# Gated cross-attention with a top-2 expert layer: experts selected on logits, first normalisation on ScalarE, all low halves of the weights on VectorE

**Profile.** One profiled execution on the slowest core, in us unless ns is written; L12 is line 12 of the kernel. 1 busy time (PEld: TensorE's weight loads), 2 busy tenths in 40 slices (PEclk: granted clock), 3 DMA queues, 4 the chain that ended last, 5 costly groups with the idle time before them and its releaser, 6 DMA issues.

```text
span 463.7 us, 10378 instructions
## 1 busy us (share of the span) xinstructions
PE 368.3 (79%) x3458; PEld 322.9 (70%) x3458; DVE 271.8 (59%) x692; ACT 191.5 (41%) x348; POOL 177.6 (38%) x258
## 2 busy tenths in 40 slices
PE   0634886988788698810799999999999999999990
PEld 0524775877677577710599998999989998877770
DVE  1279876798997998772355555544444455543320
ACT  1355867685676575200333333333333333132210
POOL 7238325445484576375002223333322222241221
PEclk9965959586686669555599999999999999999996
DMA  5997980000021021134302222223333322231201
GB/s 175 317 376 251 364 283 11 13 13 13 12 84 47 0 72 60 46 118 165 94 26 47 47 47 47 47 49 52 56 55 62 49 36 36 36 59 26 24 13 23
DMA packets 31143, 38.84 MB, mean 84 GB/s; under 512 B 3435, under 2 KB 27960, under 8 KB 31096
## 3 DMA queue, kind: packets, MB, share of 16 engines
q1 hardware_dynamic: 22856, 28.38, 19.3%
q0 software_dynamic: 7248, 9.72, 11.7%
q10 hardware_dynamic: 992, 0.09, 0.2%
HBM read 25.28 MB, written 12.90 MB: 82 GB/s over the span
## 4 chain that ended last, share of the span: by engine, by line
PE 59%; DVE 17%; issue 8%; POOL 5%; DMA 4%; ACT 3%; SPq 1%; POOLq 0%; DVEq 0%; ACTq 0%
PE pS L873 24%; PE pP L892 22%; PE pO L732 4%; POOL W L513 3%; DVE mx L1107 2%; DMA prob<-in_v_b 2%; POOL token_rows L485 2%; DVE prob L1114 2%; PE pT L798 2%; DVE qT L1174 1%; ACT W L585 1%; DVE xn L1062 1%; PE pP L723 1%; PE pO L850 1%; PE pO L787 1%
## 5 line engine op out<-in xcount | busy, mean ns | idle before, releaser
L540 POOL DMA_INDIRECT out<-rows,blk_tok x39 | 60.9, 1563 | 179.6 <-ACT rows L661 150.7
L873 PE MATMUL pS<-probT,W 128*128 128x256 f16 (+1 forms) x1104 | 116.3, 261 | 0.0
L873 PEld LDWEIGHTS pS<-probT,W 128*128 x1104 | 98.7, 99 | 14.8 <-issue 0.7
L892 PE MATMUL pP<-W,hidS 128*128 x936 | 105.9, 273 | 3.4 <-issue 2.9
L892 PEld LDWEIGHTS pP<-W,hidS 128*128 128x128 f16 x936 | 90.8, 98 | 15.0 <-issue 4.3
L1266 DVE CAST hidS<-prob 128x512 f16<-128x512 f32 x78 | 33.6, 431 | 96.7 <-PE pP L892 78.6
L513 POOL TENSOR_TENSOR W<-W 128x256 f16<-128x256 f32 x80 | 54.4, 713 | 71.7 <-ACT W L639 71.6
L652 ACT ACTIVATE prob<-pS 128x512 f32<-128x512 f32 x78 | 46.7, 598 | 60.4 <-PE pS L873 60.4
L1268 DVE TENSOR_TENSOR hidS<-prob,hidS 128x512 f16<-128x512 f32 x78 | 54.0, 693 | 2.7
L661 ACT ACTIVATE rows<-pP,blk_w 128x256 f32<-128x256 f32 x39 | 16.8, 472 | 93.2 <-PE pP L892 93.2
L732 PE MATMUL pO<-vbd,probT 128*128 128x51 f32 (+1 forms) x320 | 50.6, 318 | 0.0
(11 more groups left out here) (170 smaller groups left out, 379.7 us busy)
## 6 DMA issues: line engine op xcount, KB each, us to landing
W<-in_w SPq DMA_DIRECT2D x16, 1024.0 KB, 5.9
rows<-token_rows SPq DMA_DIRECT2D x39, 132.5 KB, 2.5
X<-in_x SPq DMA_DIRECT2D x4, 512.0 KB, 10.7
out<-X SPq DMA_DIRECT2D x16, 128.0 KB, 1.7
token_rows<-W SPq DMA_DIRECT2D x8, 132.5 KB, 3.0
out<-rows,blk_tok POOLq DMA_INDIRECT x39, 3.9
token_rows<-rows,sloti POOLq DMA_INDIRECT x32, 2.6
prob<-in_wkT SPq DMA_DIRECT2D x1, 256.0 KB
```

The source lines that it names most:

```text
L540: pool.indirect_dma_start(out=out[:, :], out_offset=bass.IndirectOffsetOnAxis(ap=blk_tok[:, n:n + 1], axis=0), in_=yb[:, i % 2, h, :], in_ ...
L873: mm = pe.matmul(hbank[s % NS][:, m * w:(m + 1) * w], We[:, at(e), k, ws, f * P:(f + 1) * P].rearrange("p o n -> p (o n)"), xT[:, xp, k, : ...
L892: mm = pe.matmul(ybank[i % 2][:, h * D:(h + 1) * D], hidS[:, s % NS, hp, m * w + h * P:m * w + (h + 1) * P], We[:, at(e), 2 + f // (KF // ...
```

**Starting point.**

| | us |
|---|---|
| time, median of 3 runs (lowest to highest) | 461.39 (459.45 to 462.69) |
| profiled execution, its own time | 465.59 |
| its span | 463.7 |
| PE busy | 368.3 (79%) |
| DVE (VectorE) busy | 271.8 (59%) |
| ACT (ScalarE) busy | 191.5 (41%) |
| POOL (GpSimd) busy | 177.6 (38%) |
| PE's wait for the first token rows from HBM, ahead of the expert stage | 19.6 |

**Task.**

```python
def _layernorm(x, axis=-1, eps=1e-05):
    m = jnp.mean(x, axis=axis, keepdims=True)
    v = jnp.var(x, axis=axis, keepdims=True)
    return (x - m) / jnp.sqrt(v + eps)

# attention: q, k, v have biases; 16 heads of 16
scores = jnp.einsum('bhqd,bhkd->bhqk', q, k) / jnp.sqrt(jnp.float32(HD))
scores = jnp.where(mask, -jnp.inf, scores)
probs = jax.nn.softmax(scores, axis=-1)
ctx = jnp.einsum('bhqk,bhkd->bhqd', probs, v)

# experts: E = 8, D = 256, F = 1024
gate_logits = jnp.einsum('bnd,de->bne', x, gate_w)
gate_probs = jax.nn.softmax(gate_logits, axis=-1)
top_k_probs, top_k_idx = jax.lax.top_k(gate_probs, 2)
top_k_weights = top_k_probs / jnp.sum(top_k_probs, axis=-1, keepdims=True)
comb = jnp.sum(jax.nn.one_hot(top_k_idx, E, dtype=x.dtype) * top_k_weights[..., None], axis=2)
h = jax.nn.gelu(jnp.einsum('bnd,edf->benf', x, w1))
expert_out = jnp.einsum('benf,efd->bend', h, w2)
output = jnp.einsum('bne,bend->bnd', comb, expert_out)

x = x + jnp.tanh(g_xattn[0]) * attention(_layernorm(x), ctx_1024, mask, ...)
x = x + jnp.tanh(g_ffn[0]) * experts(_layernorm(x), gate_w, w1, w2)
```

**Modification.**

1. Experts are selected on the logits themselves: the largest is found, masked out by adding -1e30, and the next largest found. The two shares come from one exponential of the gap (second less first): 1/(1+odds) and odds/(1+odds). Routing of a group of four tiles begins at the end of step 4g+8 rather than in 4g+9; its ranks, slots and first scatters move one step ahead with it, and the shares are worked out by a function of their own, after the ranks were asked for.
2. The first normalisation moves from VectorE to ScalarE, as x * rstd + shift; GpSimd makes the shift, -mean * rstd. ScalarE does it for tile s+1 at the end of step s.
3. VectorE makes both low halves of every step from the unscaled chunk; ScalarE's scaling pass and GpSimd's subtraction go.

```diff
...
 
 
             for s in range(NT + 2 * UNROLL):
-                step(s, s % UNROLL, s // UNROLL - 2 if s > 2 * UNROLL and s % UNROLL > 0 else None)
+                step(s, s % UNROLL, s // UNROLL - 2 if s >= 2 * UNROLL else None)
 
         def live(t):
             return not isinstance(t, int) or 0 <= t < NT
...
                 pool.tensor_scalar(ve1[:, q], mv1[:, q, 1], EPS, None, ALU.add).then_inc(ve1_done, 1)
                 pool.wait_ge(ve1_done, c + 1)
                 pool.tensor_tensor(rstd1[:, q], ve1[:, q], neghalf[:, q], ALU.pow).then_inc(rstd1_done, 1)
+                pool.tensor_scalar(nmean1[:, q], mv1[:, q, 0], -1.0, None, ALU.mult).then_inc(nmean1_done, 1)
+                pool.wait_ge(rstd1_done, c + 1)
+                pool.wait_ge(nmean1_done, c + 1)
+                pool.tensor_tensor(shift1[:, q], nmean1[:, q], rstd1[:, q], ALU.mult).then_inc(shift1_done, 1)
 
             inverse_deviation(0)
 
...
             def step(s, u, grp):
                 if s == NT + 2:
                     stand_in_rows()
-                if grp is not None and u == 3:
-                    pool.wait_ge(xn2_ready, (grp + 1) * GT)
+                if grp is not None and u == 2:
+                    pool.wait_ge(xn2_ready, min(s - GT, NT))
                     pool.wait_ge(slots_ready, grp + 1)
                     pool.wait_ge(row_meta, grp * 2 + 2)
 
...
                     pool.tensor_tensor(held[:, :], neghalf[:, 0:1], neghalf[:, 0:1], ALU.mult).then_inc(held_made, 1)
                     scatter(0, grp)
                     scatter(1, grp)
-                    if grp == NT // GT - 1:
-                        scatter(2, grp)
-                        scatter(3, grp)
-                if u == 0 and s >= 3 * GT:
+                if grp is not None and u == 3:
                     pool.wait_ge(xn2_ready, min(s - GT, NT))
-                    scatter(2, s // GT - 3)
-                    scatter(3, s // GT - 3)
-                if live(s):
-                    pool.wait_ge(w_scaled, s + 1)
-                    for c in (1, 0) if u in POOL_LOW else (1,):
-                        for n in range(0, F, PIECE):
-                            ins = pool.tensor_tensor(W[:, s * 2 + c, 1, n:n + PIECE], Wf[:, s * 2 + c + 2, n:n + PIECE],
-                                                     W[:, s * 2 + c, 0, n:n + PIECE], ALU.subtract)
-                        ins.then_inc(w_lo, 1)
+                    scatter(2, grp)
+                if grp is not None and u == 3:
+                    pool.wait_ge(xn2_ready, min(s - GT + 1, NT))
+                    scatter(3, grp)
                 if s == 1:
                     for c in range(1, 4):
                         inverse_deviation(c)
...
             act.activation(kTs[:, 0, :, :], kTf[:, :, :], ACT.Copy).then_inc(kT_hi, 1)
             act.wait_ge(qb_done, 1)
 
+            def normalise(t):
+
+                act.wait_ge(shift1_done, 1 if t < NT // 4 else 4)
+                if some(t - 1):
+                    act.wait_ge(xnT_ps, t - 1)
+                act.activation(xn[:, t % 2, :], X[:, t, :], ACT.Identity, scale=rstd1[:, t:t + 1],
+                               bias=shift1[:, t:t + 1]).then_inc(xn_ready, 1)
+
+            normalise(0)
+
             def step(s, u, grp):
                 def probabilities_out(t, r):
 
...
                     weight_high(1)
                     weight_high(0)
                 if grp is not None and u == 1:
-                    act.wait_ge(route_done, grp * 26 + 2)
-                    act.activation(rt["exp"][:, :, :], rt["shift"][:, :, :], ACT.Exp).then_inc(exp_ready, 1)
+                    act.wait_ge(gap_ready, grp + 1)
+                    act.activation(rv["odds"][:, :], rv["gap"][:, :], ACT.Exp).then_inc(exp_ready, 1)
                 t, a = s - 2, u % 2
                 if live(t):
                     act.wait_ge(shift_done, t * 2 + 2)
...
                     for g in range(NG):
                         act.activation(qT[:, a, 0, g, :], pQ[:, g * P:(g + 1) * P], ACT.Identity,
                                        bias=qb16[:, g:g + 1]).then_inc(q_hi, 1)
-                if live(s):
-                    n = act.snap(s * 2 + 2)
-                    act.wait_ge(const_made, CONSTS)
-                    act.wait_ge(w_hi, n)
-                    for c in (1, 0) if u in POOL_LOW else (1,):
-                        last = act.activation(Wf[:, at(s * 2 + c + 2), :].rearrange("p o f -> p (o f)"),
-                                              Wf[:, at(s * 2 + c + 2), :].rearrange("p o f -> p (o f)"),
-                                              ACT.Copy, scale=WSCALE)
-                    last.then_inc(w_scaled, 1)
-
+                if live(s + 1):
+                    normalise(s + 1)
             attention_steps(act, step)
 
             def gelu(i):
...
                             mm = pe.matmul(pQ[:, g * P:(g + 1) * P], wqs[:, ws, k, g * P:(g + 1) * P],
                                            xnT[:, a, xp, k, :], start=(n == 0), stop=(n == 3 * KD - 1))
                     mm.then_inc(q_ps, 1)
-                if grp is not None and u == 2:
+                if grp is not None and u == 1:
 
                     pe.wait_ge(pick_ready, grp + 1)
 
...
             dve.wait_ge(final_done, 1)
             dve.wait_ge(qb_done, 1)
 
-            SELECT = 20
+            SELECT = 11
+            SHARE = 14
+            ROUTE = 20
 
             def wide(v):
                 return v.rearrange("p (t o) -> p t o", o=1).broadcast_to([P, GT, E])
 
-            def shift_logits(g, t0):
-
-                dve.wait_ge(logit_sb, t0 + GT)
-                lg = logit[:, at(t0, GT), :]
-                dve.tensor_reduce(rv["max"][:, :], lg, AX.X, ALU.max).then_inc(route_done, 1)
-                dve.wait_ge(route_done, g * 26 + 1)
-                dve.tensor_tensor(rt["shift"][:, :, :], lg, wide(rv["max"][:, :]), ALU.subtract).then_inc(route_done, 1)
-
             def select_experts(g, t0):
 
                 R, V = rt, rv
-                base = g * 26
-                n = 2
+                base = g * ROUTE
+                n = 0
 
                 def done(ins):
                     nonlocal n
...
                 def after():
                     dve.wait_ge(route_done, base + n)
 
+                lg = logit[:, at(t0, GT), :]
                 dsc = desc[:, :].rearrange("p (o e) -> p o e", o=1).broadcast_to([P, GT, E])
                 oh1 = chosen[:, 0, at(t0, GT), :]
                 oh2 = chosen[:, 1, at(t0, GT), :]
 
-                dve.wait_ge(exp_ready, g + 1)
-                done(dve.tensor_reduce(V["sum"][:, :], R["exp"][:, :, :], AX.X, ALU.add))
-                after()
-                done(dve.reciprocal(V["rsum"][:, :], V["sum"][:, :]))
-                after()
-                done(dve.tensor_tensor(R["p"][:, :, :], R["exp"][:, :, :], wide(V["rsum"][:, :]), ALU.mult))
-                after()
-
-                done(dve.tensor_reduce(V["m1"][:, :], R["p"][:, :, :], AX.X, ALU.max))
-                after()
-                done(dve.tensor_tensor(R["eq"][:, :, :], R["p"][:, :, :], wide(V["m1"][:, :]), ALU.is_equal))
+                dve.wait_ge(logit_sb, t0 + GT)
+                done(dve.tensor_reduce(V["m1"][:, :], lg, AX.X, ALU.max))
+                after()
+                done(dve.tensor_tensor(R["eq"][:, :, :], lg, wide(V["m1"][:, :]), ALU.is_equal))
                 after()
                 done(dve.tensor_tensor(R["c"][:, :, :], R["eq"][:, :, :], dsc, ALU.mult))
                 after()
...
                 done(dve.tensor_tensor(oh1, dsc, wide(V["f1"][:, :]), ALU.is_equal))
                 after()
 
-                done(dve.scalar_tensor_tensor(out=R["p2"][:, :, :], in0=oh1, scalar=-2.0, in1=R["p"][:, :, :],
+                done(dve.scalar_tensor_tensor(out=R["rest"][:, :, :], in0=oh1, scalar=TAKEN, in1=lg,
                                               op0=ALU.mult, op1=ALU.add))
                 after()
-                done(dve.tensor_reduce(V["m2"][:, :], R["p2"][:, :, :], AX.X, ALU.max))
-                after()
-                done(dve.tensor_tensor(R["eq"][:, :, :], R["p2"][:, :, :], wide(V["m2"][:, :]), ALU.is_equal))
+                done(dve.tensor_reduce(V["m2"][:, :], R["rest"][:, :, :], AX.X, ALU.max))
+                after()
+                if g > 0:
+                    dve.wait_ge(exp_ready, g)
+                dve.tensor_tensor(V["gap"][:, :], V["m2"][:, :], V["m1"][:, :], ALU.subtract).then_inc(gap_ready, 1)
+                done(dve.tensor_tensor(R["eq"][:, :, :], R["rest"][:, :, :], wide(V["m2"][:, :]), ALU.is_equal))
                 after()
                 done(dve.tensor_tensor(R["c"][:, :, :], R["eq"][:, :, :], dsc, ALU.mult))
                 after()
...
                 done(dve.tensor_tensor(oh2, dsc, wide(V["f2"][:, :]), ALU.is_equal))
                 after()
                 dve.tensor_tensor(pick16[:, :, :], oh1, oh2, ALU.add).then_inc(pick_ready, 1)
-
```

(128 more changed lines are left out.)

**Forecast.** No single engine was taken as full over all attention steps; VectorE bounds the later half. About 3 us of added work on the path, less 6 for ScalarE's wait, less 3 for routing, gave about -6: 456 us, range 447 to 465.

**After the run.** Slower: a run takes 3.8% more time than it did.

The changed kernel took 478.56 us (median of 4, 475.39 to 480.29), the kernel before 461.49 us beside it: 1.038 times as long, 95% interval 1.032 to 1.044. The profiled execution took 478.16 us, its span 476.4 us. The traced execution of the kernel before was slower than its median (465.59 us, span 463.7), so the two traces differ by 12.7 us and the medians by 17.1. The prediction was 456 us, 447 to 465.

The account below looks back on a forecast made before the run.

Parts of the forecast that it names:

- VectorE "has room" in the early half: Attention steps: VectorE busy 12.71 of 20 us early, so added work fits there; 19.03 of 20 later, where it is the bound.
- about 5 us of added work, net: VectorE in the attention steps: its work rises by about 5 us, nearly all in the early half; about 3 lands on the path.
- 9 us of gains: Set against the added work: 6 us from ScalarE's wait for GpSimd and about 3 us from the last group's routing.
- The work itself: VectorE, attention steps: 20 more chunks, +24.2 us; back come 8.9 us normalisations, 4 us routing, 6 us contention.
- The small routing product: VectorE, in-loop routing groups: 0.65 and 0.64 us beside GpSimd's subtractions, 0.17 without; such shrinking returns 6 us in all.
- ScalarE's wait for GpSimd: Later half of attention, before splitting the next weights: 16.3 us of waiting goes, 6 us of it counted as on the path.
- The routing ahead of the expert stage: Last group's routing, hidden by nothing: selected a step earlier with a shorter chain, saving about 3 us.
- The strongest way to the other side: VectorE's low halves between attention output and q's low half set the step: about 467 us; slower overall had chance 0.21.
- the give-back: In that opposing case, 8.9 us for normalisations and what routing returns are taken off the 24.2 us of low halves.

**Why the prediction was wrong.**

**The main cause of the loss.** In the changed kernel VectorE makes both low halves of the weights, 2.35 us a step, after the attention output and before the low half of q; the kernel before made 12 of the 32 there. TensorE's transposes of the next step overwrite the PSUM tile that VectorE reads for that low half of q, so they wait for it; the values come behind the transposes, and the next attention output behind the values. Wherever VectorE waits for the values this loop sets the step, and what VectorE does inside it makes the turn longer. Moving the two low halves behind the low half of q, with not one instruction more or less, brought the time from 478.56 to 452.93 us, below the 461.4 us of the kernel before, and VectorE's wait for the values from 24.2 us to 2.1 (both from 20 to 200 us). Making both low halves on VectorE was the only part needed for the loss: put alone into the kernel before it gave 480.25 us, and taken out of the changed kernel alone it left 461.99.

The long turns of the loop came at TensorE's low clock. In the changed kernel VectorE waited 0.6 us and nothing for the values in the two steps whose first 16 value matmuls ran wholly at 2.4 GHz (1.89 us), and up to 3.1 us where they ran at 1.2 GHz (3.49 us). With filler matmuls it was the same: at most 0.9 us at 2.4 GHz, up to 3.1 at 1.2.

**The step that failed: that VectorE "has room" in the early half.** The prediction read VectorE's idle time (12.71 of 20 us busy) as room: of about 5 us of added work, net, it let 3 land on the path, and set 9 us of gains against them. The 20 low halves that were added cost 17.4 us by themselves (480.25 us with this part of the change alone, 462.90 without). The window it read was also the emptiest: VectorE was busy 46.76 of the 60 us from 60 to 120. And 3.1 of the 7.3 idle us of that window, the largest wait in it, were VectorE waiting for TensorE's values inside the loop; from 20 to 200 us it was 12.5 us. Work put before the low half of q does not fill that wait: it delays the transposes, hence the values, and the wait came back at twice its size (24.2 us). VectorE's busy time in fact fell, from 100.95 to 97.15 of 120 us in the middle of the attention steps. With the same work behind the low half of q, it did fill the idle time (112.04 of 120 us).

**The work itself was sized well.** The 32 low halves took 1216 ns each, as 1212 was assumed. The small routing product beside GpSimd's subtractions had taken 0.65 us; with those gone it took 0.19. VectorE's busy time rose by 3.4 us in all (271.8 to 275.2), where 5 were forecast. Hardly any of this told, since VectorE's total work did not set the time. The Trainium skill, "SBUF — State Buffer", section "Who interferes with whom", says that a VectorE instruction with two SBUF inputs contends with a GpSimd instruction that reads SBUF. The trace agrees, in both directions: once VectorE made the low halves, GpSimd's one-column power took 1397 ns (median), where it had taken 568.

**ScalarE's wait for GpSimd: gone, but no gain from it is seen.** It fell from 16.3 us to none, and the prediction booked 6 us for it. The steps grew from 9.51 to 10.59 us all the same. What this wait costs by itself was not isolated. Once the low halves were behind the low half of q, the whole came to 8.5 us under the kernel before; that is the sum of everything saved and added, and how much of it is this wait stays open.

**The routing ahead of the expert stage: right, a little smaller.** From the last softmax maximum to the first expert matmul 2.2 us were saved, where about 3 were forecast. The last group's slots stood 5.3 us after its last logits began to be copied (215.24 to 220.54 us), where it had been 6.6 (198.40 to 205.05): 1.3 us from the shorter chain. The rest came from GpSimd: when the slots stood in the kernel before, it was still issuing the scatters of the third group (until 206.7 us); in the changed kernel these were through at 217.8 us, ahead of the slots.

**The strongest way to the other side named the loop, and priced it 12 us short.** The prediction held against itself that VectorE makes the low halves between the attention output and the low half of q; if that loop set the step, it gave 467 us, by 24.2 us of low halves in full less 8.9 for the normalisation and what routing gives back. Of the 24.2 us 17.4 landed, not all, and the give-back did not happen: without the moved normalisation and the new routing, making both low halves on VectorE took 480.25 us, with them 478.56. The normalisation stood behind the low half of q on VectorE, and TensorE had waited for it only 0.9 us from 60 to 180 us, as it transposes other rows first. Selection and slots, too, are worked out behind the low half of q, not before it. And the clock took its share: the 320 value matmuls took 62.0 us where they had taken 50.6.

**How much of it is the clock.** TensorE was granted 0.63 of full speed from 60 to 180 us, 0.70 before; 16 value matmuls take 3.49 us at 1.2 GHz and 1.89 at 2.4. Eight filler matmuls a step raised the changed kernel to 0.77 and saved 10.7 us. But they also raised the kernel before to 0.83 and saved 7.7 us there. So the clock is a cost of both, and what the filler gave the changed kernel beyond that, about 3 us, is within the noise; 14.1 of the 17.1 us still lie between the two kernels with filler, at clocks of 0.77 and 0.83. How the 17 us split between loop and clock stays open, and no run held the clock fixed: the loop's long waits were seen where the clock was low, and the clock rose to 0.80 by reordering alone. The Trainium skill, "TensorE: Matmul & The Clock Gate", section "What's actually happening", says that the throttled rate is the default state and activity releases it. The runs agree in that direction, since mere extra matmuls raised the granted share in both kernels.

**What was left unused.** Taking the low halves off GpSimd and ScalarE was worth having in the right place: with their order changed the kernel took 452.93 us, ratio 0.984 of the kernel before. With GpSimd and ScalarE doing them as before, but the normalisation and the routing changed, it took 461.99 us, no change; ScalarE's idle time ahead of the high halves, nearly all of it a wait for GpSimd, had grown from 11.6 to 22.0 us (40 to 180 us).

**What to carry to other kernels.**

Before counting an engine's idle time as room, look at what ends it: a wait for an engine which itself waits for this one is a loop, and work placed in its path lengthens the turn instead of filling the wait, however idle the engine is: here 24.2 us of added work cost 17.4 us. When work is moved onto an in-order engine, put it behind what the others wait for; here that order was worth 25.6 us for the same instructions. Only once the loop is short does the engine's total busy time become the bound, and then moving more of the work brings less: the first of the two low halves was worth 20.3 us, the second 5.3. A loop that runs through TensorE is also to be looked at by clock: here its steps were long at 1.2 GHz and not at 2.4.

**What the hardware showed that was not expected.**

- TensorE stayed at the low clock much of the time though it was busy 103.74 of 120 us and its longest wait there was 2.7 us. Eight matmuls a step that compute nothing used made both kernels faster, by 10.7 and 7.7 us.
- GpSimd's one-column operations slowed down beside VectorE's 1.2 us low halves: the addition to 1.1 us on average (230 ns before), the power to 1.4 (0.57 before). VectorE waited for the power only once, 1.0 us; it would count where a normalisation waits for them. From 40 to 180 us of the changed kernel:

```profile
L527 POOL TENSOR_TENSOR rstd<-ve,neghalf 128x1 f32<-128x1 f32 x12 | 16.8, 1397 | 1.0
...
L525 POOL TENSOR_SCALAR ve<-mv 128x1 f32<-128x1 f32 x12 | 13.3, 1112 | 78.5 <-DVE mv L1155 78.4
```
